# Key banks read by VectorE, and the residual sum moved ahead of cosine products, in a fused attention and expert kernel

## What was changed

The rotated and plain key banks are read by VectorE (`read_keys`) with the norm weights, and ScalarE keeps only the squares of them. VectorE and ScalarE both have to be done with a key bank before TensorE fills it again. The order of VectorE's work in a step is another: `tail_sum` comes right after `u_low(.., 0)`, ahead of `k_scale` in even steps, and ahead of the second and third `turn` in odd steps; the third `turn` comes after `u_low(.., 1)`.

```diff
@@ swap (SyncE)
-                sp.wait_ge(s["rot_ev"], ROTS * g + m + 1)
+                sp.wait_ge(s["k_rot_ev" if m == 0 else "rot_ev"], ROTS * g + m + 1)
@@ bank_free (TensorE)
                     wait_read(pe, g, j - 2)
+                    if j == KPAIR:
+                        pe.wait_ge(s["k_rot_ev"], ROTS * g + 1)
+                    elif j == KPAIR + 1:
+                        pe.wait_ge(s["k_pass_ev"], g + 1)
@@ read_pair (ScalarE)
-                for i in range(2):
-                    if j >= KPAIR:
+                if j < KPAIR:
+                    need(act, s["squares_ps"], g)
+                    last = nc.scalar.activation(k_sq[:, j], src, ACT.Square, scale=2.0)
+                else:
+                    for i in range(2):
                         col = 2 * (j - KPAIR) + i
                         last = copy(qT[:, slot, :, col, :],
                                     src[:, i * GTOK:(i + 1) * GTOK].rearrange("p (b c) -> p b c", c=S),
                                     scale=qk_w[:, col:col + 1])
-                        continue
-                    col = H + 2 * j + i
-                    for r in range(2):
-                        rows = slice(r * RD, (r + 1) * RD)
-                        last = copy(keys_z[rows, slot, i, j, r, :], src[rows, i * GTOK:(i + 1) * GTOK],
-                                    scale=qk_w[rows, col:col + 1])
-                if j < KPAIR:
-                    need(act, s["squares_ps"], g)
-                    last = nc.scalar.activation(k_sq[:, j], src, ACT.Square, scale=2.0)
@@ new (VectorE)
+            def read_keys(g, slot, j):
+                s = att[SELF]
+                wait_read(dve, g, j)
+                src = proj_bank(SELF, j)[:].rearrange("p (a t) -> p a t", a=KPAIR)
+                for r in range(2):
+                    rows = slice(r * RD, (r + 1) * RD)
+                    last = tt(k_rows(slot, j, r), src[rows],
+                              qk_w[rows, H + 2 * j:H + 2 * j + 2].unsqueeze(2).to_broadcast([RD, KPAIR, GTOK]), ALU.mult)
+                if j == 0:
+                    last.then_inc(s["k_rot_ev"], ROTS)
+                else:
+                    last.then_inc(s["k_pass_ev"], 1)
@@ step (VectorE)
                 if ph == SELF and there and t % 2:
                     h_times_gram(ahead)
+                    for j in range(KPAIR):
+                        read_keys(ahead, slot, j)
                 if more:
                     softmax_sum(ph, n + 1, (t + 1) % STEPS)
                 if ph == SELF and there:
-                    turn(ahead, gi, slot, range(2) if t % 2 else range(3, ROTS))
+                    turn(ahead, gi, slot, range(1) if t % 2 else range(3, ROTS))
                     if t % 2 == 0:
                         v_low(ahead, slot)
...
                 u_low(ph, n, 0)
-                if ph == SELF and there:
-                    if t % 2:
-                        turn(ahead, gi, slot, range(2, 3))
-                    else:
-                        k_scale(ahead, slot)
                 before_ = (t - 1) % STEPS, it - (1 if t == 0 else 0)
                 ch = None
                 if type(n) is not int or n > 0:
                     ch = tail_sum(ph, n - 1, *before_)
+                if ph == SELF and there:
+                    if t % 2:
+                        turn(ahead, gi, slot, range(1, 2))
+                    else:
+                        k_scale(ahead, slot)
                 u_low(ph, n, 1)
+                if ph == SELF and there and t % 2:
+                    turn(ahead, gi, slot, range(2, 3))
```

More of the change, by code:

```diff
@@ L217, in build @@
         att = [sems("x", BOTH + ["c_in0", "c_in1", "ln_st0", "ln_st1", "cT_ps", "cT", "c_hi", "c_lo", "mask_st"]),
-               sems("s", BOTH + ["v_lo", "gram_ps", "gram_ev", "h_gram", "swap0", "swap1", "turned", "crossed", "rotated", "rot_ev", "k_half",
+               sems("s", BOTH + ["v_lo", "gram_ps", "gram_ev", "h_gram", "swap0", "swap1", "turned", "crossed", "rotated", "rot_ev", "k_half", "k_rot_ev", "k_pass_ev",
                                  "sq_added", "squares_ps", "scales", "factors", "rkb_ps", "k_scaled"])]
@@ L1480, in attention @@
                     h_times_gram(0)
+                    for j in range(KPAIR):
+                        read_keys(0, 0, j)
                     turn(0, 0, 0, range(3))
@@ L1487, in attention @@
                     h_times_gram(1)
+                    for j in range(KPAIR):
+                        read_keys(1, 1, j)
                     turn(1, 0, 1, range(3))
```

## The program it belongs to

```python
x = x + xattn(layernorm(x), ctx, mask, ...)      # 16 heads of 128, no rotation
x = x + ffn(layernorm(x), ...)                   # the part below

# ffn: attention of 64 rows, then experts
h = rmsnorm(x, ln1_w)
q, k, v = h @ wq, h @ wk, h @ wv                 # 16 query heads, 4 key heads, HD = 128
q = rmsnorm(q, qnorm_w)
k = rmsnorm(k, knorm_w)                          # over all key columns of a row
q, k = rope(q), rope(k)                          # the first 64 of 128 columns of each head:
                                                 #   rot * cos + rotate_half(rot) * sin
scores = einsum(q, k) / sqrt(128), causal
o = softmax(scores) @ v
x1 = x + o @ wo                                  # the residual sum
out = x1 + experts(rmsnorm(x1, ln2_w))           # 8 experts, top 2
```

## Where the time went without the edit

| | before |
|---|---|
| median of 3 runs | 1993.02 us |
| the profiled execution, its own time | 2001.16 us |
| its span in the profile | 1999.3 us |
| TensorE matmuls busy | 1779.2 us, 89% |
| VectorE busy | 1247.3 us, 62% |
| ScalarE busy | 797.4 us, 40% |
| GpSimd busy | 650.4 us, 33% |
| TensorE busy, granted clock, 400 to 600 us (first attention) | 198.86 of 200 us, 1.00 |
| TensorE busy, granted clock, 1100 to 1300 us (second attention) | 169.72 of 200 us, 0.94 |
| VectorE and ScalarE busy, 1100 to 1300 us | 106.36 and 82.38 of 200 us |

### One profiled run, no edit

One profiled execution on the slowest core, in us unless ns is written; L12 is line 12 of the kernel. 1 busy time (PEld: TensorE's weight loads), 2 busy tenths in 40 slices (PEclk: granted clock), 3 DMA queues, 4 the chain that ended last, 5 costly groups with the idle time before them and its releaser, 6 DMA issues.

```text
span 1999.3 us, 35332 instructions
## 1 busy us (share of the span) xinstructions
PE 1779.2 (89%) x12177; PEld 1598.5 (80%) x12177; DVE 1247.3 (62%) x2937; ACT 797.4 (40%) x1669; POOL 650.4 (33%) x497
## 2 busy tenths in 40 slices
PE   6899999999999767888988888988888897999998
PEld 6789888898888666777877777877777786888887
DVE  4467777777776835555555545655544556777776
ACT  4344443444433433434433434433433423544443
POOL 0011111111101234334324434324434422665565
PEclk8899999999999978999998989999989997999999
DMA  4001011010110311111111111111111123111200
GB/s 154 1 25 38 24 34 35 25 34 24 37 34 26 133 27 38 35 33 43 30 35 38 34 31 42 30 38 35 34 36 38 34 56 103 32 32 33 63 11 22
DMA packets 102354, 80.41 MB, mean 40 GB/s; under 512 B 9600, under 2 KB 100868, under 8 KB 101764
## 3 DMA queue, kind: packets, MB, share of 16 engines
q1 hardware_dynamic: 102276, 79.41, 13.8%
HBM read 41.62 MB, written 16.78 MB: 29 GB/s over the span
## 4 chain that ended last, share of the span: by engine, by line
PE 63%; DVE 10%; issue 8%; POOL 6%; SPq 5%; ACT 4%; DMA 4%; DVEq 0%; POOLq 0%; ACTq 0%
PE b_out L487 17%; PE b_score L487 17%; PE b_proj L487 16%; PE b_pv L487 7%; SPq L375 5%; DMA mask_rot<-qT 3%; PE b_pv L709 3%; POOL keys L1676 2%; ACT keys L915 2%; PE b_misc L487 2%; DVE keys L1423 1%; POOL prob L1659 1%; POOL mask_rot L1670 1%; DVE U L1227 1%; DVE summed L1377 1%
## 5 line engine op out<-in xcount | busy, mean ns | idle before, releaser
L487 PE MATMUL b_out<-weights,U 128*128 128x512 f32 (+1 forms) x2048 | 427.0, 365 | 97.7 <-DVE summed L1377 97.7
L487 PEld LDWEIGHTS b_out<-weights,U 128*128 128x128 f32 x2048 | 339.4, 204 | 176.6 <-issue 96.0
L487 PE MATMUL b_proj<-hT,weights 128*128 128x256 f32 x3456 | 440.8, 287 | 33.9 <-ACT k_sq L990 32.3
L487 PEld LDWEIGHTS b_proj<-hT,weights 128*128 128x128 f32 x3456 | 424.7, 193 | 40.6 <-ACT k_sq L990 38.8
L1659 POOL TENSOR_TENSOR prob<-prob,sm 128x512 f32<-128x512 f32 x128 | 143.0, 1137 | 674.2 <-DVE sm L1347 394.8
L487 PEld LDWEIGHTS b_score<-keys,qT 128*128 128x128 f32 x2048 | 249.8, 193 | 4.6
L487 PE MATMUL b_score<-keys,qT 128*128 128x64 f32 (+1 forms) x2048 | 247.3, 274 | 0.0
L915 ACT ACTIVATE U<-b_pv 128x512 fp32r<-128x512 f32 x256 | 140.0, 595 | 213.5 <-PE b_pv L487 212.5
L1227 DVE TENSOR_TENSOR U<-b_pv,U 128x512 fp32r<-128x512 f32 x256 | 164.2, 682 | 73.1 <-ACT U L915 73.1
L915 ACT ACTIVATE PT<-b_pv 128x512 fp32r<-128x512 f32 x128 | 69.7, 595 | 332.2 <-PE b_pv L709 332.2
L1227 DVE TENSOR_TENSOR PT<-b_pv,PT 128x512 fp32r<-128x512 f32 x128 | 82.5, 685 | 163.9 <-ACT PT L915 163.3
(11 more groups left out here) (152 smaller groups left out, 2562.3 us busy)
## 6 DMA issues: line engine op xcount, KB each, us to landing
mask_rot<-qT SPq DMA_DIRECT2D x256, 64.0 KB, 2.0
xin<-in_x_dram SPq DMA_DIRECT2D x16, 256.0 KB, 2.8
res<-in_x_dram SPq DMA_DIRECT2D x16, 256.0 KB, 2.9
x_scratch<-summed SPq DMA_DIRECT2D x32, 128.0 KB, 2.0
y_scratch<-ln_out SPq DMA_DIRECT2D x32, 128.0 KB, 2.1
xin<-y_scratch SPq DMA_DIRECT2D x16, 256.0 KB, 2.7
res<-y_scratch SPq DMA_DIRECT2D x16, 256.0 KB, 2.8
mask_rot<-keys SPq DMA_DIRECT2D x64, 64.0 KB, 2.0
```

The costliest lines, as they stand in the source:

```text
L487: return nc.tensor.matmul(dst, lhsT, rhs, start=start, stop=stop, skip_group_check=True)
```

## Forecast, written ahead of the run

The prediction took TensorE to bound the kernel, with its waits for VectorE's residual sum and ScalarE's key bank square. 97.7 + 32.3 + 24 - 14 = 140 us saved, so 1993 - 140 = 1853 us, range 1838 to 1884 us.

## On the chip

Faster: a run takes 6.9% less time than it did.

| | before | after |
|---|---|---|
| median | 1992.99 us (4 runs) | 1855.38 us (1854.05 to 1856.15, 4 runs) |
| ratio, 95% interval | | 0.9313 (0.9296 to 0.9329) |
| span in the profile | 1999.3 us | 1854.2 us |
| TensorE matmuls busy | 1779.2 us | 1741.6 us |
| VectorE and ScalarE busy | 1247.3 and 797.4 us | 1282.4 and 736.6 us |

What follows compares the result with a forecast made beforehand.

Steps and rivals of the forecast that it cites:

- The wait for the sum goes: Second attention stage: TensorE's output products would no longer wait for VectorE's residual sum, saving 97.7 us.
- The clock comes back: Output products after the long wait would lose no clock: about 14 groups x 1.75 = 24 us saved.
- Nearly all of the 32.3 us at the key banks goes: With key reads on VectorE, TensorE's waits before projections for ScalarE's square of a key bank would nearly vanish.
- New waits: Allowance for waits the change brings in, such as probability transposes behind U remainders: 1 us a group, 14 us.
- The way to end slower: Delayed remainders and cosine product hold the transposes, say 11 us in each of 14 groups: 2007 us; slower, chance 0.03.

## Afterwards

### Why the prediction was right

The main cause of the 137.6 us is that in odd steps VectorE no longer sits idle for partner rows with the residual sum behind it. In program order the sum stood behind a cosine product for which VectorE waited 6.66 us, and TensorE's next output products waited 5.62 us for the sum. With that one cosine product moved behind the sum and nothing else changed, the kernel took 1887.48 us instead of 1992.36 us, 104.9 us less. With the order left alone and the rows brought earlier, through a tile of their own, it took 1884.45 us, against 1995.79 us before on that chip. The cause is shown from both sides.

- **The wait for the sum goes, 97.7 us.** Right: it fell to 3.3 us, 94.4 us less. That includes the even steps' short waits, which only the reordering of even steps took away.
- **The clock comes back, 24 us.** Right in kind, too small in size. The granted clock of the stage rose from 0.94 (1100 to 1300 us) to 1.00 (1000 to 1200 us), which is the level of 2.4 GHz, and matmuls' busy time fell by 37.6 us (1779.2 to 1741.6), 31.0 us of it in the output products. The prediction took 1.75 us from one group, and that group was a cheap one: in the 14 groups the 16 products after the long wait took 4.40 to 5.46 us, 5.08 us on average, which is 2.0 us a group, or 28 us, above the 3.07 us they take without the wait. The clock term also left out what other matmuls gained, the projections for one (440.8 to 434.6 us). The Trainium skill, "TensorE: Matmul & The Clock Gate", section "What's actually happening", says the clock depends "on how busy the PE has been recently" and that activity releases the throttle. The trace agrees: right after a long wait the granted clock was 0.59 (1125.14 to 1130 us) and 16 output products took 4.85 us, and 3.07 us without the wait.
- **Nearly all of the 32.3 us at the key banks goes.** This step missed: 12.3 us stayed and only 20.0 us went. The price of the reads was right (half a bank 0.69 us forecast, 0.689 us measured, 1.4 us a bank against ScalarE's four reads). But the sum had nothing for ScalarE's square, behind which these reads stand. `read_keys` begins with `wait_read`, which waits for the end of that square: VectorE's reads started at 1145.68, right after a square that ended at 1145.65, and TensorE waited 0.77 us for the first of them. The diff had this wait in plain view. VectorE stood idle for 0.51 us until that square ended, so reads beside it would have taken back at most 0.51 of the 0.77 us, an estimate from these rows: about 8 of the 12.3 us. No run here has them beside each other, and by the same estimate the other 4 us would have stayed even so.
- **New waits, 14 us.** Right in place, smaller in size: the probability transposes wait for the U remainders 14 times, 8.4 us in all. The move of the sum ahead of the key scaling in even steps most likely still pays: without it TensorE waited 19.1 us for the sum, against 3.3 and 8.4 us with it, and the otherwise full change took 1864.35 us, against 1855.38 us. But these two were timed apart, and the intervals of their ratios to the kernel before (0.9333 and 0.9313) overlap. The same move without the key reads, together with the second cosine product of odd steps put behind the sum, took the kernel from 1887.48 to 1880.17 us on one chip, which is clearer.
- **The way to end slower**, transposes held by more than is saved, did not come: the longest of those waits is 0.7 us.

The sum of the terms as measured in the two profiles, 94.4 + 37.6 + 20.0 - 8.4 = 143.6 us, agrees with the 145.1 us between their spans. That is more than the 137.6 us of the timed runs because the profiled execution of the kernel before took 2001.16 us, 8 us above its median. That the prediction's 140 us came so close is in part luck: a key bank term 12 us too large and a clock term nearly 14 us too small cancelled each other.

The two parts are not equal. VectorE's new order alone took 1880.17 us (112 us saved), the key reads alone 1960.11 us (32 us saved). The key reads save more than their own wait, for the partner rows start earlier too and the wait for the sum fell from 97.7 to 82.3 us; that share has nothing left to give once the order is right. On top of the new order the key reads bring about 25 us (1880.17 to 1855.38 us), of which the waits at the key banks are 20 us (32.7 to 12.3 us).

### What to carry to other kernels

An engine's program order hands the latest wait on to all that stands behind it. Where a critical engine waits for a short instruction, look at what stands ahead of that instruction and what it waited for, and move the one with the late input behind it, or give that input a buffer of its own; here either edit alone brought over 100 us. When a read goes to a second engine, check whether its wait still names the first one, as the two then run one after the other. And price a wait of TensorE at more than its length: the matmuls after it can run at the lower clock, here for 2.0 us more behind a wait of 5.6 us, on the average of 14 groups. One group is too few to read that from.

### What the runs showed of the hardware

What a wait costs in clock varied from group to group, at nearly the same wait. Two of the 14 groups of the kernel before (start, duration, idle time before):

```profile
1064.94 5.46 PE L487 MATMUL b_out<-weights,U 128*128 128x512 f32 x16 [5.64 <-DVE summed L1377]
...
1303.64 4.40 PE L487 MATMUL b_out<-weights,U 128*128 128x512 f32 x16 [5.54 <-DVE summed L1377]
```

With only the key reads moved, the waits were 4.33 to 5.05 us and the same products took 4.32 to 5.46 us, so the spread among equal waits is larger than the difference between the kernels (5.08 us on average before, 4.96 us there). Waits of 1.09 to 1.16 us cost no clock at all: the products behind them took 3.01 to 3.10 us.

Cosine products on VectorE, which read two tiles of SBUF, took 0.63 to 0.69 us when GpSimd was idle as they began, or within 0.13 us of an instruction's end. With the same shape they took longer, up to 1.83 us, the more an instruction that already ran there had left. Where the cosine product began first, it was GpSimd's product that took longer, 1.77 us against 1.26 to 1.30 us (the times of GpSimd are rough). From the kernel before:

```profile
1112.58 2.50 POOL L1659 TENSOR_TENSOR prob<-prob,sm 128x512 f32<-128x512 f32 x2
...
1114.18 1.43 DVE L1413 TENSOR_TENSOR qT<-qT,cos_t 128x512 f32<-128x512 f32 x1 [1.02 <-DMA mask_rot<-qT]
...
1119.65 1.26 POOL L1670 TENSOR_TENSOR mask_rot<-mask_rot,sin_t 128x512 f32<-128x512 f32 x1 [0.17 <-POOL keys L1676]
...
1123.50 0.69 DVE L1413 TENSOR_TENSOR qT<-qT,cos_t 128x512 f32<-128x512 f32 x1 [6.66 <-DMA mask_rot<-qT]
1123.55 1.77 POOL L1670 TENSOR_TENSOR mask_rot<-mask_rot,sin_t 128x512 f32<-128x512 f32 x1 [1.30 <-DMA mask_rot<-qT]
```

The reads of key banks, with one input in PSUM, took 0.682 to 0.695 us in all 64 cases, also where a GpSimd instruction ran beside them.

In one profiled execution TensorE paused four times, 2.3 to 3.7 us each, with nothing it waited for, and there were 80 instruction packets instead of 44, 1.31 MB instead of 0.72 MB. The same kernel, run again, had 44 packets and no pause. The Trainium skill, "Runtime: NRT & Kernel Launch", section "Instruction fetch mechanics", says that instructions are fetched in blocks of 16 KiB and that a taken branch to a block no longer held stalls the engine. The 36 extra packets carry 0.59 MB, 16.4 KB each, and the pauses come one pass of the loop apart, which agrees with it; no run here shows why only some executions fetch again.
